# Narrow cross-attentions that weigh, divide and project instead of folding, in a 12-layer block on eight cores

**Trace summary.** How to read it: one execution, slowest core, us unless ns; L and a number is a source line. 1 busy time by engine, 2 the same in 40 slices (tenths; PEclk the granted TensorE clock), 3 DMA queues, 4 the chain that set the end, 5 groups by cost and what they waited for, 6 DMA issues and landing times. The chain is left out here.

```text
span 1033.0 us, 15661 instructions; the slowest of 8 cores (1019.5 to 1033.0 us)
## 1 busy us (share of the span) xinstructions
PE 852.4 (83%) x4954; PEld 678.5 (66%) x4954; DVE 696.1 (67%) x2491; ACT 412.7 (40%) x1008; POOL 333.9 (32%) x525
## 2 busy tenths in 40 slices
PE   6897898897999877686784867777898899889878
PEld 3565677686798665464673656676775679666667
DVE  5647555657312499999999999999936521454345
ACT  4553343323443554443424333342423344453333
POOL 1002231223212054554546544665732211200023
PEclk9899899989699999898896988896778779989789
DMA  4003000221300000000000000000004020000300
GB/s 105 1 2 123 1 23 1 83 101 63 117 1 12 0 2 1 1 1 1 1 2 1 1 1 1 1 1 1 2 1 167 1 92 1 11 1 1 124 15 7
DMA packets 2675, 27.59 MB, mean 27 GB/s; under 512 B 545, under 2 KB 801, under 8 KB 1570
## 3 DMA queue, kind: packets, MB, share of 16 engines
q1 hardware_dynamic: 2594, 26.59, 7.4%
HBM read 26.46 MB, written 0.13 MB: 26 GB/s over the span
## 5 line engine op out<-in xcount | busy, mean ns | idle before, releaser
L2467 DVE MAX8 top<-arena_even 128x8 f32<-128x192 f32 (+30 forms) x473 | 162.9, 384 | 0.0
L2472 DVE MATCH_REPLACE8 arena_even<-top,arena_even 128x264 f32<-128x264 f32 (+46 forms) x409 | 153.0, 380 | 0.0
L221 POOL TENSOR_TENSOR ln_rstd<-ln_var,consts 128x1 f32<-128x1 f32 x44 | 24.9, 566 | 279.8 <-DVE ln_var L191 277.7
L2360 ACT ACTIVATE arena_odd<-Dk,nb 128x264 f32<-128x264 f32 (+31 forms) x64 | 36.1, 564 | 145.5 <-POOL Dk L2155 145.2
L2240 PE MATMUL ps_c<-post_over,arena_odd 128*128 128x128 f32 (+1 forms) x384 | 71.3, 321 | 16.3 <-ACT AT L2380 9.2
L2219 PE MATMUL ps_m<-arena_even 128*128 128x264 f32 (+55 forms) x112 | 47.4, 510 | 40.3 <-ACT arena_even L2334 40.3
L1523 DVE SCALAR_TENSOR_TENSOR X<-ps_y,cw,X 128x128 f32<-128x128 f32 x90 | 25.7, 344 | 81.4 <-PE ps_y L1353 81.4
L2240 PEld LDWEIGHTS ps_c<-post_over,arena_odd 128*128 128x128 f32 (+1 forms) x384 | 55.0, 208 | 26.3 <-issue 12.9
L2153 POOL TENSOR_SCALAR Dk<-Dt,kth 128x520 f32<-128x520 f32 (+24 forms) x25 | 49.3, 1974 | 70.6 <-DVE kth L2483 70.6
L2068 PE MATMUL ps_c<-QB,KT 128*128 128x128 f32 (+1 forms) x336 | 51.5, 317 | 23.0 <-ACT AT L2380 22.1
L2068 PEld LDWEIGHTS ps_c<-QB,KT 128*128 128x128 f32 (+1 forms) x336 | 47.5, 220 | 23.6 <-issue 23.6
(11 more groups left out here) (459 smaller groups left out, 2206.0 us busy)
## 6 DMA issues: line engine op xcount, KB each, us to landing
arena_even<-w_dram SPq DMA_DIRECT2D x1, 4180.0 KB, 13.7
arena_odd<-w_dram SPq DMA_DIRECT2D x1, 4100.0 KB, 14.2
arena_odd<-w_dram SPq DMA_DIRECT2D x1, 3460.0 KB, 10.6
arena_even<-w_dram SPq DMA_DIRECT2D x1, 3076.0 KB, 10.7
arena_even<-w_dram SPq DMA_DIRECT2D x1, 2944.0 KB, 10.3
arena_odd<-w_dram SPq DMA_DIRECT2D x1, 2306.0 KB, 9.2
arena_even<-w_dram SPq DMA_DIRECT2D x1, 2057.5 KB, 8.0
arena_even<-w_dram SPq DMA_DIRECT2D x1, 1024.0 KB, 10.6
```

What stands on the lines that cost most here:

```text
L2360: act.activation(A[:, g % 4, 0:w], Dk[:, g % 3, 0:w], ACT.Exp, bias=nb[:, g % 4:g % 4 + 1], scale=scale, accum_out=den[:, g % 4:g % 4 + 1] ...
L2467: dve.max(eight(g, r, half), source(g, r, half)).then_inc(step[g % 2], 1)
L2472: dve.match_replace(source(g, 1, half), eight(g, r, half), source(g, r, half), -BIG).then_inc(step[g % 2], 1)
```

**Timings so far.**

| what | value |
| --- | --- |
| time, median of 3 runs (lowest to highest) | 1054.26 us (1032.28 to 1064.12) |
| the profiled execution's own time | 1034.86 us |
| its span, slowest core (all cores) | 1033.0 us (1019.5 to 1033.0) |
| PE (TensorE) busy | 852.4 us, 83% |
| DVE (VectorE) busy | 696.1 us, 67% |
| ACT (ScalarE) busy | 412.7 us, 40% |
| POOL (GpSimd) busy | 333.9 us, 32% |
| mean granted TensorE clock, by core | 0.887 to 0.901 |

**Task.**

```python
x = x + _L0_xattn_ref(_layernorm(x), ctx_1024, ...)       # 16 heads of 8, biases
x = x + _L1_attn_ref(_layernorm(x), ...)                  # kernelized attention
x = x + _L1_xattn_ref(_layernorm(x), ctx_1024, ...)       # 16 heads of 64, gated: the wide one
x = x + _L2_xattn_ref(...)                                # 16 heads of 8, biases
x = x + _L3_xattn_ref(...)                                # 16 heads of 8

def _L3_xattn_ref(x, context, Wq, Wk, Wv, Wo, bo):        # the narrow form
    q, k, v = heads(x @ Wq.T), heads(context @ Wk.T), heads(context @ Wv.T)
    energy = jnp.einsum('bhqd,bhkd->bhqk', q, k) / sqrt(8)
    attn = jax.nn.softmax(energy, axis=-1)
    x = jnp.einsum('bhqk,bhkd->bhqd', attn, v)
    return x.transpose(0, 2, 1, 3).reshape(B, Qlen, EMB) @ Wo.T + bo
```

**Modification.** The function `cross_attention` is now for the narrow layers alone and no longer folds. Values stay V (77 x 16 x 8). A matmul with a constant spreads V's rows over the five 128-row strips of a half's (head, key) pairs; VectorE masks them by head into Vb, with a ninth column of ones per head, so that a unit's weighing gives 8 outputs and the sum of each head. VectorE divides the outputs (64 wide), TensorE turns them once per tile, ScalarE copies, TensorE projects with Wo and the bias. GpSimd divides nothing, VectorE takes no sums of probabilities, and VectorE instead of ScalarE copies the second part of each unit's turned probabilities. The bias of the values comes as a row of a matmul. The wide layer has a function of its own, with the structure of before; its fold of the values and the copies of it move from its rounds into the end of layer 3, between the transposes that prepare the next layer, and the filler matmuls there become fewer. One constant of 128 x 680 floats is loaded at the start, ahead of the context and the first weights.

```diff
 def cross_attention(core, index, pieces, rows, dh, x):
-    LAG_TURN, LAG_WEIGH, LAG_ADD = 2, 3, 5
+    LAG_TURN, LAG_WEIGH, LAG_TURN_O, LAG_OUT = 2, 3, 4, 5
+    for r in range(NU + LAG_OUT):
+        for kind, u in (("out", r - LAG_OUT), ("scores", r), ("turn", r - LAG_TURN), ("turn_o", r - LAG_TURN_O), ("weigh", r - LAG_WEIGH)):
+            if 0 <= u < NU and (kind != "out" or u % 2 == 1) and (kind != "turn_o" or turns_o(u)):
+                program.append((kind, u))
...
             def _(pool):
-                for u in range(NU - 1):
-                    pool.wait_ge(summed, u + 1)
-                    normalise(pool, u, normed)
...
             def _(pe):
-                    context.keys(pe, bank_k)
-                    context.values(pe, bank_v)
...
-                    if r == 1:
-                        for i in range(3):
-                            context.fold_values(pe, i, bank_vw)
...
+                if not wide:
+
+                    pe.wait_ge(v_kept, NV)
+                    for c in range(NCH):
+                        ins = pe.matmul(ps_o[:, c // 4, c % 4 * P:(c % 4 + 1) * P], core.spread[0:SC, c * P:(c + 1) * P],
+                                        V[:].rearrange("p h d -> p (h d)"), start=True, stop=True)
+                    ins.then_inc(v_spread, 1)
...
+                    elif kind == "weigh":
+                                ins = pe.matmul(ps_o[:, u % 2, 0:HU * dv], PTs[:, u % 3, c, :],
+                                                Vb[:, half, c].rearrange("p h d -> p (h d)"), start=(c == 0), stop=(c == NCH - 1))
+                    elif kind == "turn_o":
+                        pe.wait_ge(o_ready, u + 1)
...
+                            both = O[:, u % 4 - 1:u % 4 + 1, :].rearrange("p u n -> p (u n)")
+                            ins = pe.transpose(turned_o, both, ident)
...
+                        pe.wait_ge(oT_ready, turns_before(u) + 1)
+                        result = bank_o("out", u)[:, 0:D]
+                        for j in range(NJ):
+                            pe.matmul(result, OT[:, u // 2 % 2, j, :], weight("wo", j), start=(j == 0), stop=False)
+                        pe.matmul(result, core.ones[:, :], core.row(rows["bo"]), start=False, stop=True).then_inc(out_made, 1)
...
             def _(dve):
+                    own_head = core.spread_heads
+                    dve.wait_ge(v_spread, 1)
+                    for half in range(2):
+                        for c0, c1 in ((0, 4), (4, NCH)):
+                            spread_v = ps_o[:, c0 // 4, 0:(c1 - c0) * P].rearrange("p (c h d) -> p c h d", h=NH, d=dh)
+                            dve.tensor_tensor(Vb[:, half, c0:c1, :, 0:dh], spread_v[:, :, half * HU:(half + 1) * HU, :],
+                                              own_head[:, c0:c1, :].unsqueeze(3).to_broadcast([P, c1 - c0, HU, dh]), ALU.mult)
+                        ins = dve.tensor_copy(Vb[:, half, :, :, dh], own_head)
+                    ins.then_inc(v_ready, 1)
...
+                        dve.tensor_copy(PTs[:, u % 3, NCH - n:NCH, :].rearrange("p h s -> p (h s)"),
+                                        ps_t[0:CW, use_no["turn", u, 1] % NB, 0:n * P]).then_inc(kept_v, 1)
...
+                            dve.wait_ge(weighted, u + 1)
+                            chain.done(dve.reciprocal(rden[:, u, :], outputs(u)[:, :, dh]))
+                        chain.wait()
...
+                        dve.tensor_tensor(O[:, u % 4, :].rearrange("p (h d) -> p h d", h=HU),
+                                          outputs(u)[:, :, 0:dh],
+                                          rden[:, u, :].unsqueeze(2).to_broadcast([P, HU, dh]), ALU.mult).then_inc(o_ready, 1)
...
 def favor_attention(core, index):
-                ahead.tensor(pe, next_bank, ps_t[:, 0:P], (1, 4, 4, 4, 2))
+                def fold_beside(n):
+                    if n < 3:
+                        context.fold_values(pe, n, context_w)
+
+                ahead.tensor(pe, next_bank, ps_t[:, 0:P], (1, 0, 0, 2, 2), fold_beside)
...
+                def keep_beside(n):
+                    if n < 3:
+                        context.keep_values(act, n, context_w)
+
+                ahead.scalar(act, next_bank, keep_beside)
...
+                sp.dma_start(core.spread_all[:], ins["spread"]).then_inc(loaded, 16)
```

More of the change, by code:

```diff
@@ L86 @@
 STRIP, STRIPS = (0, 256, 486, 718), 896
+NSPREAD = -(-HALF * SC // P)
+SPREAD, NALLSPREAD = columns(("rows", NSPREAD * P), ("heads", NSPREAD * HALF))
 class Core:
@@ L229, in gpsimd, with tensor @@
             self.power(pool, n)
-    def tensor(self, pe, bank, idle, fills):
+    def tensor(self, pe, bank, idle, fills, beside=None):
         if self.next is None:
@@ L239, in tensor @@
             pe.transpose(bank(t), self.st.core.xn[:, t, :], ident).then_inc(self.turned, 1)
+            if beside is not None:
+                beside(n)
         self.fill(pe, idle, fills[-1])
@@ L246, in fill, with scalar @@
             pe.matmul(idle, ident, ident, start=True, stop=True)
-    def scalar(self, act, bank):
+    def scalar(self, act, bank, beside=None):
         if self.next is None:
@@ L265, in scalar @@
                 act.activation(out, bank(t), ACT.Copy)
-class Context:
+            if beside is not None:
+                beside(n)
+class Folded:
     def __init__(self, st, index):
@@ L273, in __init__ @@
         self.st, self.core, self.index = st, core, index
-        self.wide = index == WIDE
-        self.pieces = ATT64 if self.wide else ATT8
-        self.nj = NH * (64 if self.wide else 8) // P
+        self.pieces = ATT64
+        self.nj = NH * 64 // P
         self.w = core.arena[index % 2]
@@ L282, in __init__ @@
         at += 2 * NCHUNK * P
-        n = STRIPS if self.wide else NCHUNK * P
-        self.VM = self.w[:, at:at + 2 * n].rearrange("p (a n) -> p a n", a=2)
-        assert at + 2 * n <= ARENA
+        self.VM = self.w[:, at:at + 2 * STRIPS].rearrange("p (a n) -> p a n", a=2)
+        assert at + 2 * STRIPS <= ARENA
         self.k_made, self.k_masked = st.sem("ctx_k_made"), st.sem("ctx_k_masked")
@@ L318, in masks @@
     def masks(self, half):
-        return self.core.const("head64" if self.wide else "head8")[:, half * HALF:(half + 1) * HALF]
+        return self.core.const("head64")[:, half * HALF:(half + 1) * HALF]
     def mask_keys(self, dve, half, bank, KM):
         heads = slice(half * HALF, (half + 1) * HALF)
[L324 to L335, removed]
@@ L337, in mask_values @@
-    def mask_values(self, dve, half, bank):
[L339 to L351, removed]
+        dve.wait_ge(self.k_made, half + 1)
@@ new lines, in mask_keys @@
+        made = bank(half)[:, 0:4 * SC].rearrange("p (j s) -> p j s", j=4)
+        dve.tensor_tensor(KM[:, heads, :].rearrange("p (j a) s -> p j a s", a=2), made.unsqueeze(2).to_broadcast([P, 4, 2, SC]),
+                          self.masks(half).rearrange("p (j a) -> p j a", a=2).unsqueeze(3).to_broadcast([P, 4, 2, SC]),
+                          ALU.mult).then_inc(self.k_masked, 1)
+    def mask_values(self, dve, half, bank):
+        dve.wait_ge(self.v_made, half + 1)
+        dve.wait_ge(self.v_cleared, 1)
+        for j in range(4):
+            ins = dve.tensor_tensor(self.VM[:, half, STRIP[j]:STRIP[j] + 2 * SC].rearrange("p (a s) -> p a s", a=2),
+                                    bank(half)[:, j * SC:(j + 1) * SC].unsqueeze(1).to_broadcast([P, 2, SC]),
+                                    self.masks(half)[:, 2 * j:2 * j + 2].unsqueeze(2).to_broadcast([P, 2, SC]), ALU.mult)
+        ins.then_inc(self.v_masked, 1)
@@ L353, in clear @@
     def clear(self, pool):
-        pool.memset(self.VM if self.wide else self.VM[:, :, HALF * SC:], 0.0).then_inc(self.v_cleared, 1)
+        pool.memset(self.VM, 0.0).then_inc(self.v_cleared, 1)
     def fold_keys(self, pe, i, bank, KM):
@@ L373, in fold_values @@
     def fold_values(self, pe, i, bank):
-        if i == 0 and not self.wide:
+        if i == 0:
             pe.wait_ge(self.v_masked, 2)
-            pe.wait_ge(self.v_cleared, 1)
         c, _ = self.pieces["wo"]
@@ L381, in fold_values @@
             out = bank(i)[:, x % 4 * P:(x % 4 + 1) * P]
[L382 to L388, removed]
+            pairs = [j for j in range(4) if 2 * SC * j < P * (part + 1) and 2 * SC * (j + 1) > P * part]
+            for j in pairs:
+                at, y = STRIP[j] + P * part - 2 * SC * j, c + (4 * half + j) * P
+                ins = pe.matmul(out, self.VM[:, half, at:at + P], self.w[:, y:y + P], start=(j == pairs[0]), stop=(j == pairs[-1]))
         ins.then_inc(self.v_folded, 1)
@@ L980, in cross_attention @@
     nc = core.nc
+    NJ = NH * dh // P
     scale = float(dh) ** -0.5
     wide = dh == 64
-    G, HU = 4, HALF
+    G, HU = 4, NH // 2
     nt = x.shape[1]
     NU = 2 * nt
+    NB = 2
+    LAG_TURN, LAG_WEIGH, LAG_TURN_O, LAG_OUT = 2, 3, 4, 5
+    K_BANK = 4
+    n_v = min(BANK, NJ * P)
+    NV = NJ * P // n_v
+    head_mask = "head64" if wide else "head8"
```

(60 more changed lines are left out.)

289 lines of the change are left out of this document (264 added, 25 removed).

**Forecast.** TensorE was taken to set the pace in the steady part, with gains at the ends. Narrow stages -2.5, -2.5, -1.5, wide stage -2.3, constant +1: -8 us on 1034.9 us, predicted 1028 us, range 1019 to 1050.

**Outcome.** Run time went down by 1.0%.

| | before | changed |
| --- | --- | --- |
| median (22 runs each, lowest to highest) | 1044.36 us (1032.28 to 1069.84) | 1037.08 us (1023.29 to 1092.44) |
| ratio to before | | 0.9895, 95% interval 0.986 to 0.993 |
| the profiled execution | 1034.86 us | 1027.13 us |
| its span, slowest core (all cores) | 1033.0 us (1019.5 to 1033.0) | 1025.4 us (1006.7 to 1025.4) |

The ratio leaves out disturbed runs, which stretch both medians. The change makes the kernel about 11 us faster (1034.9 x 0.0105), more than its interval and less than 2%.

What follows compares the result with a forecast made beforehand.

Steps and rivals of the forecast that it cites:

- TensorE sets the pace, and a unit's period stays near 3.6 us: Steady part of narrow cross-attention: VectorE's work fits beside TensorE's scores, turning and weighing, so the period stays near 3.6 us.
- The gain lies at the start, since the fold leaves it: 1 us a layer: Start of each narrow stage: twenty fold matmuls (2.5 us) leave, ten spreading matmuls and masks come, netting 1 us per stage.
- The tail gets 1.5 us shorter: Last maximum to last residual, 13.9 us: no division ahead of the turn, but a second turn and projection; 1.5 us shorter.
- Narrow layers -6.5 us in all: Three narrow stages, the last with half the units, gaining at their ends: -2.5, -2.5 and -1.5 us.
- Wide layer -2.3 us, as VectorE gets to the third maximum that much earlier: Wide stage: without the fold between second and third scores, VectorE reaches the third maximum some 2.3 us earlier; -2.3 us.
- nothing added in the kernelized attention: Kernelized attention: the moved wide fold takes the place of filler matmuls there, so it adds nothing.
- The extra constant costs 1 us: Start of the kernel: the extra constant (0.35 MB) loads ahead of the first weights, +1 us.
- TensorE might wait for ScalarE each tile and cost 1 us a unit: Rival: chain waits and late Vb start cost 1 us per unit over 20 units, about 1045 us; no separate chance given.
- 1028 us, 1019 to 1050, within 2%: Whole kernel: 1028 us forecast, range 1019 to 1050; within 2% at 0.92, faster by over 2% 0.05, slower 0.03.

**Why the kernel became faster, and where the prediction was right and wrong.**

**The main cause.** The kernel became 1% faster because in the narrow layers ScalarE now copies turned strips that are ready before it takes an exponential that still has to wait; with that order put back, the changed kernel measured 1.0014 of the one before. The terms used: a unit is one tile of 128 tokens and eight heads, a step is the time from one unit's maximum to the next, and the tail is the time from the last maximum to the last residual. Each round of ScalarE has an exponential, which waits for VectorE's shift of this round, and a copy of strips that TensorE turned for a unit two rounds back. Before, the exponential came first. The rewrite of the function also turned that around. The chain of layer 1 before, core 1: turned strips of the first unit, exponential of the third, copies, first weighing.

```profile
98.64 0.76 PE L1081 MATMUL ps_t<-consts,pr 128*128 128x128 f32 x5 [0.52 <-POOL pr L1031]
...
100.61 0.72 ACT L1134 ACTIVATE pr<-sc 128x616 f32<-128x616 f32 x1 [1.91 <-DVE sc L1174]
101.24 0.75 ACT L1143 ACTIVATE PTs<-ps_t 128x384 f32<-128x384 f32 x2
...
102.04 1.38 PE L1098 MATMUL ps_o<-arena_odd,PTs 128*128 128x128 f32 x10 [1.59 <-ACT PTs L1143]
...
103.25 0.71 PE L1081 MATMUL ps_t<-consts,pr 128*128 128x128 f32 x5
...
103.80 1.21 PE L1064 MATMUL ps_s<-arena_odd,QT 128*128 128x308 f32 x4
```

The strips are ready at 99.40 us and copied from 101.24 us. ScalarE has been idle for 1.91 us when the exponential starts at 100.61 us, 1.21 us of it behind the turned strips: the exponential stands at the head of its program and waits for a shift. The weighing waits for the copies, and behind it in TensorE's program stand the next turn and the fifth scores, so the fifth maximum comes late. The Trainium skill, page "PSUM — Partial Sum Buffer", section "Engine vs sequencer instructions", says that ScalarE's queue is a strict FIFO; by that rule a ready copy can't pass a waiting exponential, and the rows agree.

The same stretch after, core 5:

```profile
100.77 0.71 PE L1170 MATMUL ps_t<-consts,pr 128*128 128x128 f32 x5
...
101.77 0.47 ACT L1233 ACTIVATE PTs<-ps_t 128x384 f32<-128x384 f32 x1
...
102.57 0.42 DVE L1318 COPY PTs<-ps_t 128x256 f32<-128x256 f32 x1
102.68 0.72 ACT L1243 ACTIVATE pr<-sc 128x616 f32<-128x616 f32 x1 [0.44 <-DVE sc L1309]
...
103.31 1.23 PE L1188 MATMUL ps_o<-Vb,PTs 128*128 128x72 f32 x10
...
104.32 0.82 PEld L1157 LDWEIGHTS ps_s<-KM,QT 128*128 128x128 f32 x4
```

The copy starts 0.29 us behind the turned strips, ahead of the third exponential, and the weighing waits for nothing. The wait view of the layer says it in one line for each. Of before, the weight loads of the weighing (us in total, times, longest):

```profile
PEld ps_o L1098 <- ACT PTs L1143: 8.6, 7, 2.1
```

After, no wait of the weighing for ScalarE is left in that view; the largest wait of TensorE for ScalarE is the projection's:

```profile
PE ps_o L1210 <- ACT OT L1252: 2.2, 3, 0.9
```

Two kernels that change this order alone show that it is the cause. With the copy put back behind the exponential in the changed kernel, nothing else touched, the kernel measured 1.0014 (0.999 to 1.0037) of the one before: the whole gain of 1% went. With that order alone changed in the kernel before, first to last maximum of layer 1 fell from 21.91 to 18.84 us and its tail from 11.4 to 9.6 us (one execution, 1013.4 us against 1033.4 us at the lowest before). With that and one more order (shift before sum) the kernel before took 0.9823 (0.9747 to 0.9899) of its time, as good as the whole change or better.

**What the granted clock adds.** At equal clock the order is worth less than these ratios say: 1.6 us of an 8-unit layer in the changed kernel (40.0 us against 38.4 us) and 4.9 us in the kernel before (40.8 us against 35.9 us), and there are two such layers and one of half their units. In the changed kernel that makes some 4 us (an estimate, 2.5 x 1.6) of the 12 us between the ratios 0.9895 and 1.0014. The rest comes with TensorE's granted clock. From the first to the last maximum the changed kernel took 17.9 us at 1.00 in layers 1 and 7 on all eight cores; with the copy put back, 7 of these 16 stretches took 21.1 us at 0.92. The tails differ more. Of the 16 tails of the kernel before, 2 ran at 1.00 (11.4 us) and 14 at 0.68 to 0.86 (12.5 to 15.1 us). With the copy first in the kernel before, all 16 ran at 1.00 (9.6 to 9.8 us). In the changed kernel 9 ran at 0.62 to 0.66 (15.8 to 16.7 us). Four of these tails of layer 7, two of before and two of the changed kernel (length, busy us with instruction counts of PE, PEld, DVE, ACT and POOL, then granted clock, DMA share and GB/s):

```profile
805.20:816.60 11.40, 8.19 (x60) 7.03 (x61) 5.78 (x14) 4.11 (x8) 1.93 (x3) 1.00 0.01 1
```

```profile
806.10:820.20 14.10, 11.03 (x60) 9.43 (x61) 5.78 (x13) 4.12 (x9) 1.99 (x3) 0.76 0.00 1
```

```profile
799.30:811.20 11.90, 9.57 (x71) 8.09 (x70) 6.67 (x23) 3.85 (x8) 1.16 (x2) 1.00 0.01 2
```

```profile
802.90:819.60 16.70, 14.38 (x71) 12.56 (x70) 6.67 (x24) 4.40 (x9) 1.16 (x2) 0.62 0.00 1
```

So the order carries the gain, but part of it arrives as a clock that stays up. Why the clock falls in one kernel's tails and not in another's was not tested.

**What the unfolding itself does.** The best narrow layer of 8 units of each kernel, with its granted clock: before 40.8 us (1.00); before with the copy first 35.9 us (1.00); changed with the copy last 40.0 us (0.96); changed 38.4 us (0.96). So the unfolded chain gains about 0.8 us with the old order and loses about 2.4 us with the new one (38.37 against 35.93 us). Of the loss at most 0.4 us is the clock: in that layer of the changed kernel it is 0.99 to 1.00 up to the last residual and falls behind it, in a stretch of 3.93 us against 3.56 us. The rest is a tail 2.6 us longer and a start 0.45 us longer, less 0.9 us between the maxima. The unfolding shortens the early rounds, since the next shift no longer stands behind the sum on VectorE: leaving out sums and division in the old kernel took first to last from 21.91 to 20.34 us. It pays at the end, 11.9 to 12.1 us from last maximum to last residual at the best against 9.6 us. There its second turn, copy and projection stand in a row; that these make the difference is argued from the program, not tested.

**Point by point.**

- *TensorE sets the pace, and a unit's period stays near 3.6 us.* The period is right for the last rounds: steps 6 and 7 are 7.44 us together before, 7.48 us after. It failed for the earlier rounds. There TensorE waited for ScalarE, the rows by line of the kernel before said so (5.9 us of wait ahead of the weighing in layer 7, 5.3 us of it for ScalarE's copy), and the prediction passed over it. The first five steps fell from 14.5 to 10.4 us, which is the term that the sum lacked.
- *The gain lies at the start, since the fold leaves it: 1 us a layer.* Wrong. The first maximum comes 0.45 us later (4.38 us against 3.93 from the layer's start), and leaving the fold out of the kernel before shortened first to last maximum by 0.13 us.
- *The tail gets 1.5 us shorter.* Wrong for the 8-unit layers (11.4 us before, 11.9 to 12.1 after at the best), right for the last narrow layer (11.5 against 10.1).
- *Narrow layers -6.5 us in all.* The size held by luck, for other reasons: with only these layers changed the kernel measured 0.9925, which is 7.8 us, the extra load at the start included.
- *Wide layer -2.3 us, as VectorE gets to the third maximum that much earlier; nothing added in the kernelized attention.* The first is right in kind and too large, the second wrong. The third maximum came 1.55 us earlier behind the second (2.48 us against 4.03). The layer's median fell by 4.7 us, of which 1.8 us is seen between its first and last maximum at equal clock (21.82 us against 23.58); the median of the attention ahead of it rose by 1.3 us. The fold moved alone gave 0.9985 (0.9957 to 1.0013), 1.6 us, which can't be told from nothing.
- *The extra constant costs 1 us.* Mis-sized: 1.7 us (the first instruction moved from 6.3 to 8.0 us), as it waits for all the small loads together.
- *TensorE might wait for ScalarE each tile and cost 1 us a unit.* The wait is there, 2.2 us in layer 1 over three of its four tiles (0.9 us the longest) for the copy of the turned outputs, but the period did not grow with it. By its own terms this case comes to 1047 us, -8 and +20 us on 1034.9, and not to 1045.
- *1028 us, 1019 to 1050, within 2%.* The median is 1037.1 us, the profiled execution 1027.1 us, and the ratio puts the change at -10.9 us where -8 was forecast. That the sum came near is luck: the order of work that it did not see made up for a tail and a start that it saw wrongly.

The growth of the kernelized attention (layer 3), from 44.6 to 45.9 us, was not followed further. In place of eight filler matmuls between the first and second transposes of the preparation (timeline of before, then of after)

```profile
218.50 1.91 PE L246 MATMUL ps_f<-consts 128*128 128x128 f32 x8
```

```profile
222.64 3.19 PE L375 MATMUL ps_f<-arena_even 128*128 128x128 f32 x14
```

stands a first part of the fold that is 1.3 us longer, and the second transpose waits behind it. The granted clock is 0.50 in both stretches. On a core of the changed kernel that has 1.00 there the same part takes 1.73 us, and layer 3 takes 44.1 us, as on the fastest cores before. So the growth shows on cores at the low clock; that these rows make the whole 1.3 us is read from them, not tested.

**What to carry to other kernels.**

On an engine that works in program order, put what is ready ahead of what still waits, round by round: a copy that frees a bank or feeds the matrix engine goes before an exponential that waits for this round's shift. When a rewrite changes orders of work along with its idea, try the orders in the old kernel first; here one of them carried what the idea seemed to bring. When a row by line shows a wait ahead of the engine that "sets the pace", follow that wait before calling the engine busy. And compare a layer at equal granted clock first: here it made a tail 11.4 us long on one core and 14.1 us on another in the same program.

**What the runs showed of the hardware.**

- The granted clock acts on single rounds. In the wide layer of before, step 4 took 4.54 us on two cores and 6.2 us on six, in the same program; on core 1 the granted clock in that round was 0.63 of full (between its two levels of 1.2 and 2.4 GHz), and 1.00 in the stretches on either side.

```profile
229.00:236.00 7.00, 4.74 (x32) 3.78 (x31) 5.36 (x9) 3.54 (x7) 2.43 (x2) 1.00 1.03 375
236.10:240.70 4.60, 4.60 (x21) 4.11 (x22) 0.96 (x3) 1.53 (x3) 1.22 (x1) 0.63 0.32 114
240.70:246.00 5.30, 4.66 (x33) 3.79 (x33) 4.88 (x11) 1.37 (x3) 1.91 (x3) 1.00 0.01 3
```

  (the windows view of core 1: length, busy us with instruction counts of PE, PEld, DVE, ACT and POOL, then PEclk, DMA share and GB/s). TensorE had been busy for 4.74 of the 7.00 us before the clock fell. On core 5, with 4.76 of 7.00 us ahead of the same round, it stayed at 1.00.
- A weighing of 72 columns instead of 128 saves TensorE little: 1.23 us against 1.28 to 1.38 us for ten matmuls at full clock, while the ten weight loads of the first weighing take 1.19 us before and 1.20 us after.
- 340 KB more in the first loads moved the first instruction by 1.7 us. Its share of the bytes would be 1.1 us by the 4,180 KB that land in 13.7 us elsewhere (an estimate); the issue of the last small load also moved by 0.48 us (2.40 to 2.88 us), as one more stands ahead of it.
